# A Mamba stage whose weighing of states by C is shared between VectorE and GpSimd

**Profile.** The page is one execution under the profiler, slowest core; times in us unless marked ns, Lnnn a source line. Parts: engine busy times, 40 slices in busy tenths (PEclk is TensorE's granted clock), DMA queues, the critical chain, the costliest instruction groups (busy, mean ns, idle before and its releaser), DMA issues.

```text
span 1063.9 us, 16702 instructions
## 1 busy us (share of the span) xinstructions
PE 937.6 (88%) x5558; PEld 561.1 (53%) x5558; DVE 697.7 (66%) x1083; ACT 589.8 (55%) x1165; POOL 411.9 (39%) x263
## 2 busy tenths in 40 slices
PE   6679989996699899989987888999999999998776
PEld 3335545552155444544543544777777776765444
DVE  3689879986878667777315544678668668752352
ACT  3467768763466666666844773444543453443344
POOL 2597666643101110110001110457757767665001
PEclk9899999996599989999999997799999999999998
DMA  2267677849389866696203001111100100000010
GB/s 65 96 260 269 208 254 235 308 161 162 83 177 136 112 89 104 106 131 85 43 1 109 18 16 56 29 45 41 56 28 28 56 28 0 29 1 1 4 36 24
DMA packets 51396, 98.09 MB, mean 92 GB/s; under 512 B 13937, under 2 KB 27729, under 8 KB 51202
## 3 DMA queue, kind: packets, MB, share of 16 engines
q1 hardware_dynamic: 45394, 74.24, 31.4%
q10 hardware_dynamic: 5936, 23.00, 5.9%
HBM read 78.01 MB, written 16.68 MB: 89 GB/s over the span
## 4 chain that ended last, share of the span: by engine, by line
PE 58%; DVE 7%; ACT 6%; issue 4%; POOL 2%; DMA 1%; SPq 1%; ACTq 0%; POOLq 0%; DVEq 0%
PE ps L1481 10%; PE ps L1504 10%; PE ps L885 7%; PE ps L861 7%; PE ps L831 6%; PE ps L1448 4%; PE ps L915 3%; DVE arena L1000 2%; PE ps L1213 2%; ACT arena L1315 2%; PE ps L1461 1%; POOL arena L1593 1%; DMA arena<-arena 1%; PE ps L1522 1%; DVE arena L1264 1%
## 5 line engine op out<-in xcount | busy, mean ns | idle before, releaser
L1593 POOL TENSOR_TENSOR arena<-arena 128x800 f32<-128x800 f32 x96 | 185.0, 1927 | 112.9 <-ACT arena L1565 112.1
L941 ACT ACTIVATE arena<-ps 128x400 f32<-128x400 f32 (+1 forms) x384 | 168.0, 503 | 81.5 <-PE ps L885 80.3
L980 DVE TENSOR_REDUCE arena<-ps 128x1 f32<-128x512 f32 (+3 forms) x273 | 163.2, 652 | 63.0 <-PE ps L831 58.7
L1565 ACT ACTIVATE arena<-arena 128x400 f32<-128x400 f32 x192 | 101.0, 536 | 133.4 <-DVE arena L1623 133.2
L1623 DVE TENSOR_TENSOR arena<-ps,arena 128x400 f32<-128x400 f32 x192 | 106.3, 568 | 89.0 <-PE ps L1504 88.9
L1481 PE MATMUL ps<-arena 128*128 128x400 f32 (+1 forms) x384 | 150.6, 501 | 0.4 <-issue 0.4
L885 PE MATMUL ps<-arena 97*128 97x200 bf16 (+1 forms) x768 | 122.6, 256 | 20.9 <-DMA arena<-arena 15.8
L582 POOL TENSOR_TENSOR arena<-arena 128x800 f32<-128x800 f32 x63 | 118.5, 1896 | 43.2 <-DVE arena L690 26.7
L831 PE MATMUL ps<-arena 128*128 128x512 bf16 (+3 forms) x312 | 125.1, 411 | 10.0 <-DVE arena L1000 5.2
L690 DVE TENSOR_TENSOR_SCAN arena<-ps,arena 128x400 f32<-128x400 f32 x128 | 119.6, 977 | 20.7 <-POOL arena L582 8.6
L885 PEld LDWEIGHTS ps<-arena 97*128 97x128 bf16 (+1 forms) x768 | 64.4, 99 | 83.0 <-issue 31.9
(11 more groups left out here) (210 smaller groups left out, 1342.9 us busy)
## 6 DMA issues: line engine op xcount, KB each, us to landing
arena<-b_rows SPq DMA_DIRECT2D x64, 400.0 KB, 4.9
arena<-k_parts SPq DMA_DIRECT2D x56, 361.0 KB, 11.1
k_parts<-arena ACTq DMA_DIRECT2D x8, 1083.0 KB, 6.7
v_rows<-arena ACTq DMA_DIRECT2D x8, 816.0 KB, 10.6
arena<-v_rows SPq DMA_DIRECT2D x8, 816.0 KB, 19.4
ctxT<-ctx_t ACTq DMA_DIRECT2D x8, 722.0 KB, 9.7
ctxT<-ctx_t SPq DMA_DIRECT2D x8, 722.0 KB, 4.1
arena<-ctx SPq DMA_DIRECT2D x8, 704.0 KB
```

Source lines behind the costliest of these rows:

```text
L941: nc.scalar.activation(PT[kt % 2][0:n, g * HT:(g + 1) * HT], PS[0:n, QK_BANKS[g], 0:HT], ACT.Exp).then_inc(exp_done, 1)
L980: nc.vector.tensor_reduce(MX[0:m, t, c:c + 1], PS[0:m, max_bank(unit), 0:KC[c][1]], X_AXIS, ALU.max).then_inc(mx_read, 1)
L1593: nc.gpsimd.tensor_tensor(DS[0:n, :], PT5[kt % 2][0:n, :], (ZERO if kt == 0 else DS)[0:n, :], ALU.add).then_inc(ds5, 1)
```

**Timings so far.**

| what | value |
| --- | --- |
| time before, median of 3 | 1062.86 us (1062.28 to 1063.9) |
| the profiled execution's own time | 1065.72 us |
| span of the profile | 1063.9 us |
| PE busy | 937.6 us (88%) |
| VectorE (DVE) busy | 697.7 us (66%) |
| ScalarE (ACT) busy | 589.8 us (55%) |
| GpSimd (POOL) busy | 411.9 us (39%) |
| DMA | 98.09 MB, mean 92 GB/s |

**Task.**

```python
def _selective_scan(u, dt, A, Bm, Cm, Dp, z):
    h0 = jnp.zeros((u.shape[0], u.shape[1], A.shape[1]), u.dtype)
    def step(h, inp):
        dt_l, u_l, B_l, C_l = inp
        h = jnp.exp(dt_l[..., None] * A) * h + (dt_l * u_l)[..., None] * B_l[:, None, :]
        return (h, jnp.einsum('bdn,bn->bd', h, C_l))
    xs = tuple((jnp.moveaxis(a, -1, 0) for a in (dt, u, Bm, Cm)))
    _, ys = jax.lax.scan(step, h0, xs)
    y = jnp.moveaxis(ys, 0, -1) + Dp[None, :, None] * u
    return y * jax.nn.silu(z)
...
out_f = _mamba_dir(xz, conv_w, ...)
out_b = _mamba_dir(xz[..., ::-1], conv_wb, ...)
y = out_f + out_b[..., ::-1]
return jnp.einsum('bdl,od->blo', y, out_proj_w)
```

**Modification.** Fourteen of the 64 units (s = 6, 10, ... 58) are "by pool". For these GpSimd, not VectorE, multiplies the states by C, in place, in a buffer CSB into which a DMA has broadcast the row of C from DRAM, and TensorE makes no broadcast of C and adds CSB to Y. GpSimd does this ahead of the input of unit s+3. The rows of C are stored to DRAM with those of B. H gets a third buffer, and a scan waits for the weighing of three units ago, not of two. The order of TensorE's and VectorE's other work stays.

```diff
-        H = [f32(T) for _ in range(2)]
+        H = [f32(T) for _ in range(2)] + [SQ]
+        CSB = [NORMED, Z]
...
+        def by_pool(s):
+            return s % 4 == 2 and 6 <= s < UNITS1 - 3
+        def dve_units(s):
+            return sum(not by_pool(i) for i in range(s))
+        def pool_units(s):
+            return s - dve_units(s)
+        def weighed(engine, s):
+            if by_pool(s):
+                engine.wait_ge(g_pool, pool_units(s) + 1)
+            else:
+                engine.wait_ge(g_ready, dve_units(s) + 1)
+        def product(s):
+            return CSB[pool_units(s) % 2] if by_pool(s) else G[dve_units(s) % GRING]
...
# TensorE
                 if s > 0:
-                    nc.tensor.wait_ge(g_ready, s)
+                    nc.tensor.wait_ge(g_ready, dve_units(s))
...
             def add_y(s, j):
-                nc.tensor.wait_ge(g_ready, s + 1)
-                m = nc.tensor.matmul(... half(G[s % GRING], j) ...)
+                weighed(nc.tensor, s)
+                m = nc.tensor.matmul(... half(product(s), j) ...)
...
                 if s > 0:
-                    bcast_c(s)
+                    if not by_pool(s):
+                        bcast_c(s)
...
# GpSimd
+            def weigh_pool(s):
+                i = pool_units(s)
+                nc.gpsimd.wait_ge(c_ld[i % 2], 16 * (i // 2 + 1))
+                nc.gpsimd.wait_ge(scanned, 2 * s + 2)
+                nc.gpsimd.tensor_tensor(CSB[i % 2], H[s % 3], CSB[i % 2], ALU.mult).then_inc(g_pool, 1)
...
             for s in range(UNITS1):
+                if s >= 3 and by_pool(s - 3):
+                    weigh_pool(s - 3)
                 if s > 0:
                     input_of(s)
...
# SyncE
-                nc.sync.dma_start(a["b_rows"][d], X32[d][0:NST, :]).then_inc(rows_st, 16)
+                nc.sync.dma_start(a["b_rows"][d], X32[d][0:2 * NST, :]).then_inc(rows_st, 16)
...
+                if by_pool(s):
+                    i = pool_units(s)
+                    if i >= 2:
+                        nc.sync.wait_ge(y_added, s - 8 + 1)
+                    nc.sync.dma_start(CSB[i % 2], a["b_rows"][d, NST + n:NST + n + 1].broadcast_to([128, T])).then_inc(c_ld[i % 2], 16)
...
# VectorE
-                if s >= 2:
-                    nc.vector.wait_ge(g_ready, s - 1)
+                if s >= 3:
+                    weighed(nc.vector, s - 3)
...
-                    o, p, w = half(H[s % 2], j), ...
+                    o, p, w = half(H[s % 3], j), ...
...
             def weigh(s):
-                nc.vector.wait_ge(c_mm, s + 1)
+                g = dve_units(s)
+                nc.vector.wait_ge(c_mm, g + 1)
                 nc.vector.wait_ge(scanned, 2 * s + 2)
...
-                nc.vector.tensor_tensor(two(G[s % GRING]), two(H[s % 2]), PS[:, C_BANK:C_BANK + 2, 0:HT], ALU.mult).then_inc(g_ready, 1)
+                nc.vector.tensor_tensor(two(G[g % GRING]), two(H[s % 3]), PS[:, C_BANK:C_BANK + 2, 0:HT], ALU.mult).then_inc(g_ready, 1)
...
-                weigh(s)
+                if not by_pool(s):
+                    weigh(s)
...
-    a["b_rows"] = nc.dram_tensor("b_rows", (2, NST, T), F32, kind="Internal").ap()
+    a["b_rows"] = nc.dram_tensor("b_rows", (2, 2 * NST, T), F32, kind="Internal").ap()
```

More of the change, by code:

```diff
@@ L238, in build @@
         dec_ready, win_ready, scanned, g_ready = sem("dec_ready"), sem("win_ready"), sem("scanned"), sem("g_ready")
-        y_added, yz_ready = sem("y_added"), sem("yz_ready")
+        y_added, yz_ready, g_pool, c_ld = sem("y_added"), sem("yz_ready"), sem("g_pool"), [sem("c_loaded0"), sem("c_loaded1")]
         def interior(v):
@@ L311, in add_y @@
             def add_y(s, j):
-                nc.tensor.wait_ge(g_ready, s + 1)
-                m = nc.tensor.matmul(PS[:, Y_BANK + j, 0:HT], wts["ident"], half(G[s % GRING], j), start=False, stop=(s % (2 * NST) == 2 * NST - 1), skip_group_check=True)
+                weighed(nc.tensor, s)
+                m = nc.tensor.matmul(PS[:, Y_BANK + j, 0:HT], wts["ident"], half(product(s), j), start=False, stop=(s % (2 * NST) == 2 * NST - 1), skip_group_check=True)
                 if j == 1:
@@ L682, in scan @@
                     nc.vector.wait_ge(win_ready, s)
-                if s >= 2:
-                    nc.vector.wait_ge(g_ready, s - 1)
+                if s >= 3:
+                    weighed(nc.vector, s - 3)
                 for j in range(2):
                     nc.vector.wait_ge(dec_ready, 2 * s + j + 1)
-                    o, p, w = half(H[s % 2], j), PS[:, DEC_BANK + j, 0:HT], half(WIN[s % 3], j)
+                    o, p, w = half(H[s % 3], j), PS[:, DEC_BANK + j, 0:HT], half(WIN[s % 3], j)
                     if d == 1:
@@ L696, in weigh @@
             def weigh(s):
-                nc.vector.wait_ge(c_mm, s + 1)
+                g = dve_units(s)
+                nc.vector.wait_ge(c_mm, g + 1)
                 nc.vector.wait_ge(scanned, 2 * s + 2)
-                if s >= GRING:
-                    nc.vector.wait_ge(y_added, s - GRING + 1)
-                nc.vector.tensor_tensor(two(G[s % GRING]), two(H[s % 2]), PS[:, C_BANK:C_BANK + 2, 0:HT], ALU.mult).then_inc(g_ready, 1)
+                if g >= GRING:
+                    nc.vector.wait_ge(y_added, max(i for i in range(s) if not by_pool(i) and dve_units(i) == g - GRING) + 1)
+                nc.vector.tensor_tensor(two(G[g % GRING]), two(H[s % 3]), PS[:, C_BANK:C_BANK + 2, 0:HT], ALU.mult).then_inc(g_ready, 1)
             def gate(h):
```

**Outcome.** Change in run time: +0.72%.

The kernel became 0.7% slower: median 1073.14 us (1066.49 to 1077.69, 13 runs) against 1064.63 us (1062.28 to 1069.24, 13 runs); the ratio is 1.0072, 95% interval 1.0050 to 1.0093. I had forecast 1056 us. The profiled execution took 1076.27 us, its span is 1074.1 us against 1063.9 us.

What follows compares the result with a forecast made beforehand. VectorE was taken to bound the Mamba stage, TensorE close behind. 13.5 us saved, less 3.5 us for decays and 3 us for late rows, gave 7 us, so 1056 us, range 1049.5 to 1062.5.

Steps and rivals of the forecast that it cites:

- the stages behind would only shift: Stages after the Mamba stage: claimed to move in time only, with no gain or loss of their own in the sum.
- the 28 removed broadcast matmuls: TensorE in the Mamba stage: losing them saves about 14 x 0.5 = 7 us, keeping it just below VectorE's new pace.
- VectorE's relief: Mamba stage: the weighing of 14 units leaves VectorE, 14 x 0.963 = 13.5 us gained.
- expected net gain of 7 us: Whole kernel: 13.5 - 3.5 - 3 = 7 us saved, giving 1056 us.
- 3.5 us for scans that wait for ScalarE's decays: After units without VectorE weighing, the next decay starts only when the scan before ends: 0.25 us each, 3.5 us lost.
- 3 us for late rows: Fourteen more 400 KB loads meet busy DMA engines, where GpSimd already waits for rows of B: 3 us lost.
- stays under: Mamba stage: GpSimd, with about 27 us of added weighing, still needs less time than VectorE; no loss counted.
- the third state buffer keeps the scans from waiting for it: Mamba stage: with three state buffers VectorE's scans do not wait for GpSimd; no loss counted.
- The 9.4 against 10.7 us for four units: Mamba stage: four units cost GpSimd 5 x 1.885 = 9.4 us, VectorE 4 x 2.92 - 0.96 = 10.7 us.
- The other side that I named: Late C and B rows make GpSimd stall scans over 1.1 us per pool unit, 16 us, about 1069 us; slower 0.14.

**Why the prediction was wrong.**

**The main cause of the outcome: TensorE's instruction stream got 70 instructions shorter, and unrolled code of a later stage came to stand badly against the borders of its instruction blocks.** I had forecast 1056 us; the changed kernel took 1073.14 us against 1064.63 us. The prediction said that the stages behind would only shift, and that step failed. In the profiles the Mamba stage's units took 197.08 us before and 197.48 us after, while batches 1 to 7 of the cross-attention stage behind it, untouched by the change, went from 225.1 to 237.0 us, more than the whole difference of the spans (10.2 us). In it TensorE pauses inside runs of matmuls between which no wait stands, at a border of blocks of 256 instructions each time. Two runs show the places of the blocks as the cause. With 70 idle instructions put back into the changed kernel its ratio to the kernel before fell from 1.0072 (1.0050 to 1.0093) to 1.0013 (0.9986 to 1.0039), and the seven batches took 226.6 us. With 186 idle instructions, 256 - 70, added to the kernel before and nothing else, the ratio rose to 1.0056 (1.0035 to 1.0077). In the one profile of that kernel, its fastest execution, batches 1 and 6 were long as in the changed kernel (37.2 and 34.5 us against 31.6 and 31.5 before), but three others were short, so that the seven took 226.6 us; the loss of its median is shown by the times and not by a trace. A kernel with the same 186 instructions in two places took 236.9 us for the seven, but it had also lost 5.9 us at its start. The failed step is thus one that the sum put at nothing: the 28 removed broadcast matmuls were counted as 7 us of work saved on TensorE, not as instructions that give the code behind them its place.

The Trainium skill, Runtime: NRT & Kernel Launch, section Instruction fetch mechanics, says that an engine's instructions are refilled in blocks of 16 KiB, 256 instructions, by its own DMA queue, and that crossing a border is mostly hidden. The size agrees with the traces (packets of 16,384 bytes, pauses a multiple of 256 apart). "Mostly" agrees too: of the 18 borders in batches 1 to 7 three cost over 0.8 us before and four after. But what is not hidden is enough to decide this change, up to 2.99 us at a border.

How a border comes to cost time is only partly shown. At the four pauses of the changed kernel the packet of the block began 10.4 to 12.2 us after TensorE had passed the border before, at the other borders at most 9.1 us after; so it is late there. Ahead of the 2.29 us pause data filled 100% of the DMA engines. That the full engines delay the block is read from this and was not tried by a run without that traffic. Of the 11.9 us the pauses of over 0.8 us make 3.6 us (5.1 us before, 8.7 us after), and 7.4 us are longer busy time of TensorE for the same matmuls (203.08 against 210.45 us), at a granted clock of 0.95 or less in batches 1 to 6 (stretches at 1.2 in place of 2.4 GHz), where three of the six had 1.00 and one 0.99 before. How much of it is chance stays open, as executions of the kernel before alone range from 1057.02 to 1071.12 us.

**VectorE's relief.** That 14 weighings, 13.5 us, would leave VectorE was right: its busy time in 58 to 245 us fell from 165.00 to 150.77 us. It turned into idle time: ahead of the scans 28.6 us against 13.6 us. Of the expected net gain of 7 us nothing arrived: 0.4 us lost, within the 1 us by which two profiles of one kernel differ. So the prediction failed in the Mamba stage too, and this alone would have put it outside its range, which ended at 1062.5 us: with the blocks back in their places the changed kernel still took 1067.47 us.

**What was given back.** Two terms were priced, 3.5 us for scans that wait for ScalarE's decays and 3 us for late rows. Scans held up by ScalarE went from 7.3 to 11.7 + 2.0 = 13.7 us, so the first term was nearer 6.4 us. GpSimd's waits for rows of B went only from 11.1 to 12.2 us. The largest term was put at nothing: that GpSimd "stays under" VectorE, and that the third state buffer keeps the scans from waiting for it. Scans held up by GpSimd went from 1.7 to 14.6 us. The 9.4 against 10.7 us for four units was an average. In the first units GpSimd also splits rows of the second direction and makes the next step sizes, and was busy 28.12 of the 30 us from 60 to 90 us even before the change. With weighings added it works there without a break, VectorE waits up to 2.74 us at once, and from the first scan of unit 4 to that of unit 15 it took 38.70 us, against 34.12 us before and 33.86 us when GpSimd weighed nothing before unit 18. TensorE, which adds products in order, also began to wait for GpSimd, 7.8 us for one of its two buffers.

**A gain that I did not see.** The third state buffer lets a scan start without waiting for the weighing just ahead of it on VectorE. Alone, in one profile, it took the pace from 2.84 to 2.66 us a unit and the stage to 191.15 us, 5 to 6 us less than before. Set against this, the weighing by GpSimd did not bring 13.5 us but cost 197.48 - 191.15 = 6.3 us; with 11 units in place of 14 it still cost 1.9 us (193.07 us). On the whole kernel the third buffer alone gave 0.9985 (0.9955 to 1.0015): where its 5 us went, or whether they are there, these runs can't tell.

**The other side that I named.** I put the strongest way to slower at rows that land so late that GpSimd, with twice the work after such a unit, stalls the scans by over 1.1 us a time, 1069 us in all. Half of this happened: the scans' waits for GpSimd grew by 12.9 us, 0.92 us for each of the 14 units. But rows were not the reason (they landed in 5.6 instead of 4.9 us), and the stage did not get longer by it, as the relief and the third buffer paid for it. That the time came near 1069 us is luck: the kernel with all this but the blocks in their old places was level with the kernel before, within 0.4%.

**What to carry to other kernels.**

When a change adds or removes instructions on an engine that runs long unrolled code later, compare the later stages too, and look for "issue" pauses inside runs of equal instructions; before the change is judged, put idle instructions in, where the engine waits anyway, so that the count up to that code is the same modulo 256. Work given to a second engine is to be priced unit by unit, where that engine's other duties fall, not by its average. And a buffer more can pay by itself, where an instruction waits for the one just ahead of it on its own engine.

**What the hardware showed that I had not expected.**

- TensorE pauses of 0.8 to 4.3 us inside straight code of the cross-attention stage, at block borders, in all eight profiles, even in those of the kernel before. In the changed kernel the block's packet began 2.7 to 3.4 us before TensorE went on.
- An already met wait costs TensorE's sequencer 0.106 us, measured on the rows of added ones; 120 of them did not fit into the 7.4 us in which TensorE waited for its first loads.
- VectorE starts a scan 1.05 us after the start of a 0.96 us weighing when it must wait for its semaphore, and 0.91 us after it when it need not: 0.14 us for a wait on the instruction just ahead, up to 0.18 us from scan to scan.
